# Eight node groups' gate stage placed in the second layer's loop, with a twelve-tile ring for the gathered rows

**Profiler page.** The page is one execution under the profiler, slowest core; times in us unless marked ns, Lnnn a source line. Parts: engine busy times, 40 slices in busy tenths (PEclk is TensorE's granted clock), DMA queues, the critical chain, the costliest instruction groups (busy, mean ns, idle before and its releaser), DMA issues.

```text
span 2745.1 us, 27998 instructions
## 1 busy us (share of the span) xinstructions
PE 2265.5 (83%) x9412; PEld 1184.8 (43%) x9412; DVE 1782.6 (65%) x3858; ACT 1052.2 (38%) x1818; POOL 1132.4 (41%) x869
## 2 busy tenths in 40 slices
PE   8899999999999589995266676649998898389886
PEld 4455555555555355452122111124444553255365
DVE  7889888988787842446744344634666668457853
ACT  2365656555556441211533222321221132365553
POOL 3767645377835634302556556421110100223232
PEclk9999999999999799997689888769999798599898
DMA  7243433534442444637755565661120202222222
GB/s 250 84 127 106 121 106 119 137 111 119 120 130 77 121 120 140 106 101 187 210 151 149 141 170 140 150 197 30 46 60 20 70 15 60 82 66 70 58 58 54
DMA packets 217442, 300.51 MB, mean 109 GB/s; under 512 B 102523, under 2 KB 103018, under 8 KB 215777
## 3 DMA queue, kind: packets, MB, share of 16 engines
q1 hardware_dynamic: 111070, 215.73, 26.3%
q0 software_dynamic: 106240, 83.12, 12.7%
HBM read 173.41 MB, written 160.66 MB: 122 GB/s over the span
## 4 chain that ended last, share of the span: by engine, by line
PE 63%; DVE 14%; POOL 6%; issue 6%; DMA 5%; ACT 5%; SPq 0%; POOLq 0%; DVEq 0%; ACTq 0%
PE bank L2069 9%; PE bank L313 9%; PE bank L297 9%; PE bank L1019 7%; POOL arena L1678 4%; PE bank L2664 3%; PE bank L289 3%; PE bank L999 3%; POOL arena L1111 2%; PE bank L304 2%; DMA arena<-y_table,ids 2%; PE bank L305 2%; PE bank L2547 2%; PE bank L1734 2%; PE bank L425 2%
## 5 line engine op out<-in xcount | busy, mean ns | idle before, releaser
L1111 POOL DMA_INDIRECT arena<-x_table,idd x120 | 151.9, 1266 | 649.5 <-DVE arena L2334 157.0
L2069 PE MATMUL bank<-arena 128*125 128x512 f32 x640 | 294.0, 614 | 1.4 <-DVE Md L2288 0.7
L1678 POOL DMA_INDIRECT arena<-y_table,ids x180 | 229.3, 1274 | 156.7 <-DMA y_table<-arena 90.2
L297 PE MATMUL bank<-arena 128*125 128x512 f32 x640 | 286.6, 602 | 8.8 <-DMA ident<-ident_in 8.8
L1734 PE MATMUL bank<-arena 125*125 125x512 f32 x360 | 208.4, 712 | 103.4 <-DMA arena<-y_table,ids 95.7
L313 PE MATMUL bank<-arena 128*125 128x512 f32 x640 | 278.5, 593 | 2.1 <-ACT arena L508 1.8
L1891 DVE SCALAR_TENSOR_TENSOR arena<-arena,v,bank 125x512 f32<-125x512 f32 x180 | 134.3, 746 | 191.5 <-PE bank L1734 184.1
L1027 ACT ACTIVATE arena<-bank 128x500 f32<-128x500 f32 (+1 forms) x210 | 114.9, 589 | 282.4 <-PE bank L971 145.9
L826 POOL TENSOR_TENSOR arena<-arena,rowv 125x512 f32<-125x512 f32 x80 | 99.7, 1275 | 293.9 <-PE bank L289 247.2
L1019 PE MATMUL bank<-arena 128*125 128x512 f32 x480 | 211.8, 599 | 7.7 <-DVE arena L1596 4.9
L1787 ACT ACTIVATE bank<-arena 125x512 f32<-125x512 f32 x180 | 107.5, 600 | 270.7 <-DVE arena L1891 266.9
(11 more groups left out here) (406 smaller groups left out, 4392.1 us busy)
## 6 DMA issues: line engine op xcount, KB each, us to landing
y_table<-arena SPq DMA_DIRECT2D x36, 896.0 KB
p_table<-arena SPq DMA_DIRECT2D x25, 896.0 KB
z_table<-arena SPq DMA_DIRECT2D x25, 896.0 KB
x_table<-arena SPq DMA_DIRECT2D x25, 896.0 KB
arena<-x_cols SPq DMA_DIRECT2D x20, 1000.0 KB, 6.3
arena<-x SPq DMA_DIRECT2D x20, 896.0 KB
out<-arena SPq DMA_DIRECT2D x20, 896.0 KB
x_by_src<-arena SPq DMA_DIRECT2D x5, 896.0 KB
```

What stands on the lines that cost most here:

```text
L297: i = nc.tensor.matmul(b[0:P, :], xT[:, k, j * P:(j + 1) * P], W1r[:, k, :], start=k == 0, stop=k == KC - 1)
L1111: nc.gpsimd.indirect_dma_start(out=dst, out_offset=None, in_=table, in_offset=bass.IndirectOffsetOnAxis(ap=idx, axis=0), bounds_check=limi ...
L1678: nc.gpsimd.indirect_dma_start(out=V1[0:P, t, :], out_offset=None, in_=Yd[i % 2], in_offset=bass.IndirectOffsetOnAxis(ap=ids[:, 2, t:t + 1 ...
L2069: i = nc.tensor.matmul(b[0:P, :], fT[:, k, j * P:(j + 1) * P], W[:, k, :], start=k == 0, stop=k == KC - 1)
```

**Timings so far.**

| what | value |
|---|---|
| time, median of 3 | 2749.62 us (2748.89 to 2762.73) |
| the profiled execution, its time and its span | 2746.86 us, span 2745.1 us |
| TensorE, VectorE, ScalarE, GpSimd busy | 83%, 65%, 38%, 41% |
| chain that ended last | TensorE 63%, VectorE 14%, GpSimd 6%, issue 6%, DMA 5%, ScalarE 5% |
| one step of the full node pass (TensorE) | 44.6 us |
| first gather of each pass of the second layer | 1391.5, 1435.2, 1479.1, 1520.7, 1564.4, 1608.6, 1651.4, 1693.7, 1739.1 us |
| gathers in those passes | 180, 1266 ns each; 3.9 us from issue to landing (median, 3.0 to 8.7) |

**Reference program.**

```python
x0, x1 = split_irreps(x)                       # 128 | 128 x 3
n1 = jnp.sqrt(jnp.sum(x1 * x1, axis=-1) / 3.0)
g = jax.nn.silu(jnp.concatenate([x0, n1], -1) @ W_g1 + b_g1) @ W_g2 + b_g2
xg = merge_irreps(g[:, :MUL], x1 * g[:, MUL:, None])
x = irrep_linear(xg, W_nd0, b_nd0, W_nd1)      # then W_o0, W_o1, 2 * old x, layer norm
```

```python
Ax = jax.ops.segment_sum(sup[:, None] * out[edge_col], edge_row, num_segments=n)
out = (x * b + (Ax + out) * a) / denom
```

**Patch.** Stages C and S, and the transposes of the rows for C, leave the node pass for groups 5 to 12. Their rows are stored to memory in the node pass and loaded again in the second layer: pass i works on late group i-1, its sums and norm follow at the beginning of the pass after. The gathered rows no longer have a place of their own for each of the 20 tiles but a ring of twelve; rows that are not gathered get weight zero in place of a zeroed tile. The ring of banks goes from five to four, three others serve the late groups. The loops of the second layer are written out. One sum for a later bias row and the load of `w32s` go to other places, and half a megabyte of a matrix for a later layer is stored away and loaded back.

```diff
+LATE = range(5, 13)
+NF = len(LATE)
...
-                 ("c_x", "L", "t", 4), ("c_o", "C", "r", 4)]
-        LAG = {"A": 0, "B": 1, "L": 2, "C": 3, "S": 4}
+                 ("c_x", "X", "t", 4), ("c_o", "C", "r", 4)]
+        LAG = {"A": 0, "B": 1, "L": 2, "X": 2, "C": 3, "S": 4}
...
-            return not isinstance(s, int) or 0 <= s - LAG[stage] < NG
+            return 0 <= s - LAG[stage] < NG and not (stage in "XCS" and s - LAG[stage] in LATE)
...
+        def sp_late(sp, n):
+            sp.wait_ge(B["x3"], 4 * n + 4)
...
+            sp.dma_start(dst[0:HI], X3[n % 2][0:HI]).then_inc(F["x3_put"].s, 16)
+            sp.dma_start(dst[HI:P], X3[n % 2][HI:P]).then_inc(F["x3_put"].s, 16)
...
             def step(i, par):
-                first = isinstance(i, int) and i == 1
+                first = i == 1
+                if i >= 3:
+                    late_out(sp, i - 3)
                 for t0, t1 in Y_STORES:
...
+                    if t1 == 8 and i >= 3 and i - 1 < NF:
+                        sp.wait_ge(*F["out"].full(32 * (i - 2)))
+                        late_load(sp, i - 1)
...
+        RINGV = 12
...
+        def ring(t):
+            return V1[:, ET - RINGV + t % RINGV, :]
...
+        LATE_SILU, LATE_GATE = {8: 0, 11: 1}, 15
+        LATE_G1, LATE_G2, LATE_XG = {3: (0, 0), 4: (0, 1), 6: (1, 0), 7: (1, 1)}, {10: 0, 11: 1}, (13, 14, 15)
...
-        RING1 = 5
+        RING1 = 4
...
-            for g in range(EG):
-                pool.wait_ge(P_sum, TG * (g + 1))
-                nc.gpsimd.memset(V1[:, g * TG:(g + 1) * TG, :], 0.0).then_inc(zr, 1)
-            pool.wait_ge(zr, EG)
-
             for i in range(1, ITERS):
                 pool.wait_ge(y_put, i * Y_PUT)
                 for t in range(ET):
+                    if t >= RINGV and (t - RINGV) % TG == 0:
+                        pool.wait_ge(P_sum, i * ET + t - RINGV + TG)
                     nc.gpsimd.indirect_dma_start(
-                        out=V1[0:P, t, :], out_offset=None, in_=Yd[i % 2],
+                        out=ring(t), out_offset=None, in_=Yd[i % 2],
...
                     pe.wait_ge(P_cr, i * ET + (t + 1 - ET))
-                    nc.tensor.matmul(bank[t % RING1][0:P, :], Ss[:, t, :], V1[:, t, :], start=False,
+                    if i <= NF:
+                        if t in LATE_G1:
+                            late_gate_first(i - 1, *LATE_G1[t])
+                        if t in LATE_G2:
+                            late_gate_second(i - 1, LATE_G2[t])
+                    nc.tensor.matmul(bank[t % RING1][0:P, :], Ss[:, t, :], ring(t), start=False,
                                      stop=True, skip_group_check=True).then_inc(P_sum, 1)
...
+                if i <= NF:
+                    late_products(i - 1)
+                if i < NF:
+                    late_rows_T(i)
...
+            def late_first(n):
+                if n < NF:
+                    if n:
+                        act.wait_ge(*F["xg"].full(3 * n))
+                    for q, k in enumerate((1, 2, 3, 0)):
+                        late_moved(n, q, x3F[:, k, :])
+                if n:
+                    act.wait_ge(*F["sc"].full(n))
+                    nc.scalar.activation(sr[:, 3, 0, :], sr[:, 3, 0, :], ACT.Sqrt).then_inc(F["rt"].s, 1)
+                    act.wait_ge(*F["rc"].full(2 * n))
+                    for j in range(TG):
+                        nc.scalar.activation(RF[(n - 1) % 2][:, j, :], RF[(n - 1) % 2][:, j, :], ACT.Identity,
+                                             scale=rs[:, 3, j:j + 1], bias=nb[:, 3, j:j + 1]).then_inc(F["y"].s, 1)
+                if n < NF:
+                    act.wait_ge(*F["sqs"].full(2 * n + 2))
+                    nc.scalar.activation(n1F, xgF[:, 0, :], ACT.Sqrt, scale=1.0 / 3.0).then_inc(F["n1"].s, 1)
...
+        def late_tail(dve, i):
+            if i:
+                late_sums(dve, i - 1)
+                late_moments(dve, i - 1)
+            if i < NF:
+                late_squares(dve, i)
+            if i:
+                late_scale(dve, i - 1)
+            if i < NF:
+                late_square_sums(dve, i)
...
-            with dve.Fori(2, ITERS - 1) as i:
+            for i in range(2, ITERS - 1):
+                late_tail(dve, i - 1)
                 step(i)
+            late_tail(dve, ITERS - 2)
```

More of the change, by code:

```diff
@@ L127, in gnn_kernel, with __init__, full @@
              "sq sqs n1 xg o bn ag sc rt rc y out".split()}
+        class Arrival:
+            def __init__(self, s, base):
+                self.s, self.base = s, base
+            def full(self, n):
+                return self.s, n + self.base
+        F = {"x3_put": Arrival(sem("late_x3_put"), 0)}
+        for k, s_, base in (("rows_in0", A["x_in0"], 16 * NG), ("rows_in1", A["x_in1"], 16 * NG),
+                            ("maps_in", A["xt_in"], 16 * NG), ("spill", s_wo, 16), ("ps", A["xb"], 4 * NG),
+                            ("moved", B["tg"], 4 * NG), ("summed", B["wq"], 4 * NG), ("sq", C["sq"], 3 * NGN),
+                            ("sqs", C["sqs"], 2 * NGN), ("n1", C["n1"], NGN), ("xg", C["xg"], 3 * NGN),
+                            ("o", C["o"], 4 * NGN), ("bn", C["bn"], 4 * NGN), ("ag", C["ag"], NGN),
+                            ("sc", C["sc"], NGN), ("rt", C["rt"], NGN), ("rc", B["rc"], 2 * NG),
+                            ("y", C["y"], 4 * NGN), ("out", C["out"], 32 * NGN), ("back", wm_rdy, 1)):
+            F[k] = Arrival(s_, base)
+        XFd = nc.dram_tensor("late_rows", (NF * GR, D), F32).ap()
         def wcol(a, n):
@@ L267, in pe_step @@
         def pe_step(pe, c, st_, s, par):
-            nL, nC = s - LAG["L"], s - LAG["C"]
-            hA, hB, hL, hC = (has(s, k) for k in "ABLC")
+            nL, nC = s - LAG["L"], gated(s - LAG["C"])
+            hA, hB, hL, hX, hC = (has(s, k) for k in "ABLXC")
             def t_bank(part, i):
@@ L503, in act_step @@
         def act_step(act, c, st_, s, par):
-            nB, nL, nC, nS = (s - LAG[k] for k in "BLCS")
+            nB, nL = s - LAG["B"], s - LAG["L"]
+            nC, nS = gated(s - LAG["C"]), gated(s - LAG["S"])
             def evac(part, i, dst, parts=128, func=ACT.Identity, **kw):
@@ L618, in act_step @@
                                      ACT.Identity).then_inc(NT_sb, 1)
-            if has(s, "L"):
-                if has(s, "C"):
-                    act.wait_ge(C["xg"], 3 * nC + 3)
+            if has(s, "X"):
+                if gated(nL):
+                    act.wait_ge(C["xg"], 3 * gated(nL))
                 for k in range(KC):
@@ L1348, in sp_L0 @@
             sp.dma_start(Ss, src_row[0].rearrange("(t f) -> t f", f=P).partition_broadcast(P)).then_inc(rec_back, 16)
+            sp.dma_start(rowv[:, R_FFN, :], rows[R_LN1B].partition_broadcast(128)).then_inc(w2_in, 16)
+            sp.dma_start(J1[:, 0, :], rows[R_L2B2].partition_broadcast(P)).then_inc(w2_in, 16)
             for g in range(EG):
@@ L1372, in store_tiles, with late_load, late_out @@
             sp.dma_start(dst[HI:P], rows[HI:P, t0:t1, :]).then_inc(s, 16)
+        def late_load(sp, n):
+            src, done = grows(XFd, n), F[f"rows_in{n % 2}"].s
+            sp.dma_start(RF[n % 2][0:HI], src[0:HI]).then_inc(done, 16)
+            sp.dma_start(RF[n % 2][HI:P], src[HI:P]).then_inc(done, 16)
+        def late_out(sp, n):
+            sp.wait_ge(*F["y"].full(4 * n + 4))
+            dst = grows(out, LATE[0] + n)
+            sp.dma_start(dst[0:HI], RF[n % 2][0:HI]).then_inc(F["out"].s, 16)
+            sp.dma_start(dst[HI:P], RF[n % 2][HI:P]).then_inc(F["out"].s, 16)
         def sp_L1(sp, c):
@@ L1379, in sp_L1 @@
             sp.dma_start(EM[:, :], Y[P - 1:P, :, :]).then_inc(m_in, 16)
+            sp.wait_ge(*e1_v[EG - 1].full(16 * TG))
+            sp.wait_ge(T_sb, KC * len(JOBS0))
+            sp.wait_ge(*F["x3_put"].full(32 * NF))
+            late_load(sp, 0)
+            sp.dma_start(Sx_d, spilled).then_inc(F["spill"].s, 16)
+            sp.wait_ge(s_w2, 16 * 5)
+            sp.dma_start(mF, maps_d.rearrange("p (m c) -> p m c", c=128)[:, M_OUT0:M_OUT1 + 1:2, :]).then_inc(
+                F["maps_in"].s, 16)
             def step(i, par):
-                first = isinstance(i, int) and i == 1
+                first = i == 1
+                if i >= 3:
+                    late_out(sp, i - 3)
                 for t0, t1 in Y_STORES:
-                    sp.wait_ge(P_out, t1 if first else i * ET + (t1 - ET))
+                    sp.wait_ge(P_out, (i - 1) * ET + t1)
                     store_tiles(sp, Yd[par], t0, t1, CR if first else Y, y_put)
+                    if t1 == 8 and first:
+                        sp.wait_ge(*F["spill"].full(16))
+                        sp.dma_start(outcF, maps_d[0, M_OUTC * 128:M_END * 128].partition_broadcast(P)).then_inc(
+                            F["maps_in"].s, 16)
+                        late_load(sp, 1)
+                    if t1 == 8 and i >= 3 and i - 1 < NF:
+                        sp.wait_ge(*F["out"].full(32 * (i - 2)))
```

(143 more changed lines are left out.)

64 lines of the change are left out of this document (47 added, 17 removed).

**Estimate beforehand.** The prediction took TensorE, busy for all 150 us of the stretch, to bound the node pass. It summed 75 us gained less 24 for the second layer less 3 for spill and reloads, about 48 us, to 2702 us, between 2662 and 2740.

**Outcome.** The kernel now needs 1.2% more time.

The changed kernel takes 2784.61 us (median of 4 runs, 2780.01 to 2788.61), the kernel before 2749.26 us beside it. The ratio is 1.0117, with a 95% interval of 1.0093 to 1.0141: it is slower by 35 us, or 1.2%. The profiled execution has a span of 2780.3 us, against 2745.1 before.

What follows compares the result with a forecast made beforehand.

Steps and rivals of the forecast that it cites:

- the gain of the node pass: Node pass: eight groups' gate work leaves saturated TensorE, at most 90 us; 65 to 85 us expected, 75 in the sum.
- the cost in the second layer and behind it: Second layer: 24 us in the sum for late work over eight passes, plus 3 us for the spill and reloads.
- The step that failed: Node pass: TensorE sets the time, so removing 11.3 us a group shortens a step from 44.6 to about 33 us.
- 1 to 3 us a step: Node pass: deduction from the gain for GpSimd products, VectorE's and ScalarE's statistics and loads coming close to the path.
- that wait: Node pass: early steps without a gate already wait for the residual rows put in the banks; no separate size given.
- the 33 us that were forecast: Node pass: length of a step after the gate stage leaves, about 33 us from 44.6.
- The price in the second layer: Second layer: 2 to 4 us more on each of eight passes, 16 to 32 us.
- the main one given: Second layer, between passes: VectorE's 12 to 14 us tail behind TensorE's output products makes the first update 2 to 4 us late.
- That part of the reasoning, that the late work fits: Second layer: VectorE has some 11 us free for a 12 to 14 us tail; much of the delay is caught up.
- The way to the other side: Second layer: late gate roots and products delay TensorE's fifth tile, the ring stops gathers; 10 to 12 us a pass, about 2770.
- Three microseconds for spill and reloads: Separate cost term of 3 us for the spill and the reloads, subtracted from the expected gain.

**Why the prediction was wrong.**

The kernel was forecast to take 2702 us and took 2784.61, slower by 35 us where it should have been faster by 48. Of these 83 us, 75 are the gain of the node pass, which did not come; the other 8 are the cost in the second layer and behind it, put at 27 us and measured at 35.

**The main cause.** The node pass gave back nothing, because it is bound by two limits that lay within a microsecond of each other, and the change took work from only one. Eight steps lost some 11.3 us of TensorE's work each, and the second layer still began at 1391.6 us, as before (1391.5). TensorE fell from fully busy to 110 of 133 us in three steps, and a step took 44.1 us in place of 44.6. The second limit is a ring of waits through all engines. From the feed-forward product through TensorE's next product and ScalarE's root to VectorE's summed rows it takes 16.8 us, and four groups of work on GpSimd take 21 us. A small VectorE operation ends only with the last of these groups. From there the root, the normalised rows and the bias rows, which ScalarE puts in the banks, take 6.3 us, and then comes the next feed-forward product. Three experiments bear this out. Cutting GpSimd's bias add to 8 columns in the changed kernel brought these steps to 37.0 to 40.3 us where no records are written, and the second layer's start to 1350.9 us. Putting ScalarE's bias rows ahead of its normalised rows took 3.0 us off a step, the length of those rows, and the kernel fell to 2760.2 us, 1.0029 of the time before in place of 1.0117. The same cut of the add in the kernel before left its steps at 44.62 us: there TensorE set them.

**The step that failed** was the one from engines' busy times to the gain: as TensorE is busy for the whole stretch and VectorE for 132 of 150 us, the 11.3 us a group come back but for 1 to 3 us a step. It read engines by their busy time, and a ring is bound by latency with every engine partly idle. GpSimd's 76 us of 150 looked harmless. The warning was in the profile of before: the bias rows that the feed-forward product waits for were finished 0.7 us before TensorE needed them, and two early steps had already waited for them. The prediction named that wait in one clause, and for all such limits it took off 1 to 3 us a step, where the ring took 10.8 of the 11.3 in a plain step and, over the eight, all of it. (8 to 24 us off 90 is 66 to 82 us, where it wrote 65 to 85; nothing hangs on that.)

**A further limit lay behind the ring.** With GpSimd's add cut the steps still did not come near the 33 us that were forecast. TensorE's output product of the first layer's node stage, the statistics of its rows, the root, the normalised rows and the bias rows form another way round, of 37 to 40 us. So even with GpSimd's add cut, a plain step was 4.3 to 7.6 us shorter than in the kernel before, and not 11.3.

**What hid the ring.** One of its links is a VectorE operation on 125 x 4 values that took 5.11 us beside four GpSimd adds, and 0.28 us when these adds were 8 columns wide. It ended within 0.02 us of the last add. The Trainium skill, page "SBUF — State Buffer", section "SBUF: two separate sides", says that GpSimd and VectorE operations of certain kinds share a pair of ports, that the one which starts first holds it for its whole instruction, and that the other is fully blocked. The trace agrees that it was blocked; here the small operation stayed so for four adds in a row and not for one. Such time counts as busy, and the chain of waits shows no GpSimd where GpSimd sets the pace.

**The price in the second layer** was put at 2 to 4 us on each of eight passes, 16 to 32 us. Measured were 30.7 us, at the upper end, for another reason than the main one given, so that the range held is in part luck. The prediction spoke of VectorE's and TensorE's late work in the gap between passes and gave the transfers a sentence without a number. With the late loads and stores cut to 21 of 125 partitions and all the computing kept, the passes took 44.3 us against 47.3, and 43.5 before, and the kernel 2755.6 us, 1.0016 of the time before. So some 24 of the 30.7 us (22 to 34, as the passes of like kernels differ) are the megabyte in and the megabyte out of each pass. In these passes a gather landed 5.4 us after its issue in the median and up to 11.3 us after it, where it was 3.9 and 7.6 before, and 4.1 and 7.5 with the transfers cut. A pass is a chain of store, gather, product and update, and late landings lengthen it, while 95 us more work on VectorE vanished in its gaps. That part of the reasoning, that the late work fits, was near: some 0.9 us a pass are left for it.

**The way to the other side** that the prediction named, late roots and products in front of the fifth tile and the ring of twelve stopping the gathers, at about 2770 us, is not what happened. The ring of gathered tiles stopped the queue for over a microsecond once, for 1.9 us.

**Three microseconds for spill and reloads** was low if the 5.9 us between the ninth pass and the third layer are theirs. They are not the late rows' transfers: with these cut, that stretch still took 79.7 us, against 79.8 in the changed kernel and 73.9 before. The ninth pass has the longest landing of a gather, 17.2 us in the changed kernel, 16.5 with the late transfers cut and 8.7 before. The reload of the stored half megabyte and of `w32s` are issued there, but no run left them out, so the cause stays open. With GpSimd's add cut in the changed kernel, the passes took 389.1 us, 10.7 more than without that cut, so the gain and the cost do not simply add up; why stays open too. The earlier bias rows and the narrow add were not tried together, so it is not shown how much of the 90 us is to be had once both ways round are shortened.

**What to carry to other kernels.**

Before work is taken off a saturated engine, trace one turn of the loop without that work: start at what the engine's next turn waits for and follow it back through the others until it closes. The slack at the closing point, here 0.7 us a step, is about all that the change can give, however long the work that leaves. When one ring is opened, look for the next: here it stood at 37 to 40 us. And work put into the gaps of a chain that goes through memory is to be priced by its transfers first, above all where these run beside the gathers that the chain waits for.

**What the runs showed of the hardware.**

- A VectorE operation on 125 x 4 values took 5.11 us beside four back-to-back GpSimd adds of 125 x 512, 2.35 us when it met them half way, and 0.28 us ahead of adds of 125 x 8. Here a busy time far above the size of the operation was a wait for another engine.
- TensorE pays for standing still. After 7.1 us of waiting, the eight feed-forward matmuls took 2.09 us where they took 1.14 in the full steps, and the sixteen behind them 8.4 to 8.6 us where they took 7.13. The granted clock was 0.92 over three late steps and 1.00 before; the eight matmuls ran near the lower of the two levels, 1.2 GHz, the full steps at 2.4 GHz. These 2.2 to 2.4 us lie on the ring, so part of what the gate's work gave back came in again as slower work. After waits of only 2.3 us, with GpSimd's add cut, the eight took 1.14, 1.68, 1.74 or 2.08 us.
- With 0.63 of the DMA engines' time busy against 0.55, the median landing of a gather in the eight passes rose from 3.9 to 5.4 us and the longest from 7.6 to 11.3; with the late transfers cut and a share of 0.56 they were 4.1 and 7.5. A mean share far below full says little of the landing that a chain waits for.
